# Preactivated convolutional attention: q and k rows in a ring of three buffers, three products per tile on ScalarE

## The edit

For k0, q0 and k_rest ScalarE makes three products in place of two, from row 1 on, and VectorE six taps in place of seven; row 0 has all nine taps on VectorE. For v it stays at two products. The first product is written into the convolved row's own buffer, the others one after the other into the tile's product buffer, from which a DMA adds each to the row. Convolved rows of q and k have a ring of three buffers in place of two, those of v four in place of three. ScalarE's wait for a free row buffer stands before the first product; VectorE no longer waits for one. A place in the u ring is free once ScalarE's three products of the row and VectorE's tap 5 of the row before are done. The first half of a row pair is convolved at the end of the odd row ahead of it, before that row's scores. ScalarE's order: the third product of k0 behind the first two pixel copies of k0, those of q0 and k_rest behind the squares of k0; the first two of k0 for row r + 3 behind the squares of k_rest and ahead of the row pair's copy, those of q0 and k_rest at the end of the step. The bias of k0 is made ahead of the other tiles'. The squares' discarded output goes to one buffer of four slots in place of two.

```diff
-FIRST_ON_DVE = 2
+PRODUCTS = {m: 3 if m in DVE_TILES else 2 for m in DVE_TILES + STAGE2}
+def products(m, r):
+    return 0 if m in DVE_TILES and r == 0 else PRODUCTS[m]
+def tap_count(m, r, k):
+    return sum(len(TAPS) - products(m, n) for n in range(r)) + k - products(m, r) + 1
+def made(m, r, n):
+    return sum(products(m, i) for i in range(r)) + n + 1
+def added(m, r, n):
+    return sum(products(m, i) - 1 for i in range(r) if products(m, i)) + n
...
-        conv = {"k0": two(0, 8), "q0": two(16, 4), "k_rest": two(24, 4), "q_rest": [conv_mem[:, 32:36]] * 2,
-                "v0": two(0, 8) + [conv_mem[:, 24:32]], "v_rest": two(16, 4) + [junk[0][:, :, :]]}
+        conv = {"k0": two(0, 8) + [result_slots[:, 0:8]], "q0": two(16, 4) + [result_slots[:, 8:12]],
+                "k_rest": two(24, 4) + [logits_mem[:, 0:4 * W].rearrange("p (s w) -> p s w", w=W)],
+                "q_rest": [conv_mem[:, 32:36]] * 3,
+                "v0": two(0, 8) + [conv_mem[:, 24:32], qk_mem[:, 2 * HEADS * W:].rearrange("p (s w) -> p s w", s=8)],
+                "v_rest": two(16, 4) + [conv_mem[:, 32:36], junk[:, :, :]]}
+        product_of = {"k0": product_mem[:, 0:8], "q0": product_mem[:, 8:12], "k_rest": product_mem[:, 12:16],
+                      "v0": product_mem[:, 0:8], "v_rest": product_mem[:, 8:12]}
+
+        def conv_of(m, r):
+            if m in STAGE1:
+                return conv[m][r % 3]
+            return conv[m][(r - 1) % 4] if r else conv[RING_OF[m]][(ROWS1 + r) % 3]
...
@@ GpSimd
-                pool.dma_start(first(m, r), second(m, r), accum_op=ALU.add).then_inc(second_added[m], DMA)
+            def add_product(m, r, n):
+                pool.wait_ge(product_made[m], made(m, r, n))
+                pool.dma_start(conv_of(m, r), product_of[m], accum_op=ALU.add).then_inc(product_added[m], DMA)
+            def add_products(tiles, r):
+                for n in range(1, max(PRODUCTS[m] for m in tiles)):
+                    for m in tiles:
+                        if n < PRODUCTS[m]:
+                            add_product(m, r, n)
...
@@ TensorE, by_pixels
                 if r % 2 == 0:
                     convolve_row_pair(r, 1)
                     to_pixels("q_rest", r, (0, 1))
+                elif r + 1 < ROWS1:
+                    convolve_row_pair(r + 1, 0)
                 make_scores(r)
...
@@ ScalarE, take_u: when a place of the u ring is free
-                            act.wait_ge(taps_done[tile], tap_count(step, k))
+                                if products(tile, row):
+                                    act.wait_ge(product_made[tile], made(tile, row, products(tile, row) - 1))
+                                row, k = (row - 1, 5) if products(tile, row) == 3 else (row, 2)
+                                act.wait_ge(taps_done[tile], tap_count(tile, row, k))
...
+            def free_conv(m, r):
+                if m in STAGE1:
+                    if r >= 3:
+                        used(act, m, r - 3)
...
+            def product(m, r, n):
                 g, i = first_set(m) + r, NAMES.index(m)
                 act.wait_ge(u_evac, u_count(g, m))
+                if n == 0:
+                    free_conv(m, r)
+                    to = conv_of(m, r)
                 else:
+                    tile, row, last = (m, r, n) if m in STAGE1 or added(m, r, n) > 1 else (RING_OF[m], ROWS1 - 1, PRODUCTS[RING_OF[m]])
+                    if added(tile, row, last) > 1:
+                        act.wait_ge(product_added[tile], DMA * (added(tile, row, last) - 1))
+                    to = product_of[m]
+                act.activation(to, u[m][:, g % 4, :, n:n + W], ACT.Identity, scale=taps[:, i, n:n + 1]).then_inc(product_made[m], 1)
...
@@ ScalarE, take_step
                 if r + 2 < ROWS1:
-                    end_products(DVE_TILES, r + 2)
+                    end_products(DVE_TILES[:1], r + 2)
                 take_u(groups[1])
                 take_pixels("k0", r, (2, 3))
...
                 take_u(groups[2])
...
                 take_pixels("q0", r, (0, 1))
                 if r + 1 < ROWS1:
                     square("k0", r)
+                if r + 2 < ROWS1:
+                    end_products(DVE_TILES[1:], r + 2)
...
                 take_u(groups[3])
                 take_pixels("k_rest", r, (0, 1))
                 if r + 1 < ROWS1:
                     square("q0", r)
...
                 take_u(groups[4])
...
+                square("k_rest", r)
+                if r + 3 < ROWS1:
+                    begin_products(DVE_TILES[:1], r + 3)
                 if r % 2 == 0:
                     take_row_pair(r, 1)
-                square("k_rest", r)
-                if r % 2 == 0:
                     take_pixels("q_rest", r, (0, 1))
                     square("q_rest", r)
+                elif r + 1 < ROWS1:
+                    take_row_pair(r + 1, 0)
+                if r + 3 < ROWS1:
+                    begin_products(DVE_TILES[1:], r + 3)
...
@@ VectorE, tap
-                if k == FIRST_ON_DVE:
-                    before = first(m, r)
-                    dve.wait_ge(second_added[m], DMA * (r + 1))
...
-                    elif r >= 2:
-                        used(dve, m, r - 2)
+                acc = conv_of(m, r)
+                if k == products(m, r):
+                    if k:
+                        dve.wait_ge(product_added[m], DMA * added(m, r, k - 1))
```

More of the change, by code:

```diff
@@ L206, in conv_preact_core @@
         logits = logits_mem[0:LQ, 0:HEADS * LK].rearrange("p (h n) -> p h n", h=HEADS)
-        junk = [sb(f"junk{n}", [P, OWN, W]) for n in range(2)]
+        junk = sb("junk", [P, OWN, W])
         result = sb("result", [P, 2, OWN, OUT_COLS])
-        second_mem = sb("second_mem", [P, 8, W])
+        product_mem = sb("product_mem", [P, 16, W])
         u_start = {m: PAD * sum(U_RING[n] * SLOTS[n] for n in STAGE1[:i]) for i, m in enumerate(STAGE1)}
@@ L271, in conv_preact_core @@
         u_ready, u_evac = sem("u_ready"), sem("u_evac")
-        first_made = {m: sem(f"first_made_{m}") for m in first_mem}
-        second_made = {m: sem(f"second_made_{m}") for m in first_mem}
-        second_added = {m: sem(f"second_added_{m}") for m in first_mem}
+        product_made = {m: sem(f"product_made_{m}") for m in PRODUCTS}
+        product_added = {m: sem(f"product_added_{m}") for m in PRODUCTS}
         taps_done = {m: sem(f"taps_done_{m}") for m in NAMES}
@@ L289, in conv_preact_core @@
         CONSTS, LATE_CONSTS, EXTRA_COPIES = 6, 3, 12
-        squares = [(m, r) for r in range(ROWS1) for m in STAGE1 if m != "q_rest" or r % 2 == 0]
+        squares = [(m, r, part) for r in range(ROWS1) for m in STAGE1 if m != "q_rest" or r % 2 == 0 for part in range(SLOTS[m] // 4)]
         squared_at = {square: n + 1 for n, square in enumerate(squares)}
@@ L296, in used @@
             engine.wait_ge(small_ready, small_index[m, r, SLOTS[m] // 2 - 1 if m != "q_rest" else 1] + 1)
-            engine.wait_ge(squared, squared_at[m, r])
+            engine.wait_ge(squared, squared_at[m, r, SLOTS[m] // 4 - 1])
         block = ctx.enter_context(nc.Block())
@@ L343, in copy_extra @@
                 for rows, to in sources:
-                    sp.dma_start(v_extra[r % 2][to:to + EXTRA], conv[tile][r % 3][rows[0]:rows[0] + EXTRA, rows[1]:rows[1] + OWN]).then_inc(
+                    sp.dma_start(v_extra[r % 2][to:to + EXTRA], conv_of(tile, r)[rows[0]:rows[0] + EXTRA, rows[1]:rows[1] + OWN]).then_inc(
                         extra_copied[r % 2], DMA)
@@ L399, in add_out @@
                 pool.dma_start(out[:, r], result[:, r % 2], accum_op=ALU.add).then_inc(out_stored[r % 2], DMA)
-            for r in range(ROWS1):
-                for m in DVE_TILES:
-                    add_second(m, r)
+            for r in range(1, ROWS1):
+                add_products(DVE_TILES, r)
             for r in range(2):
-                for m in STAGE2:
-                    add_second(m, r)
+                add_products(STAGE2, r)
             for r in range(ROWS2 + 1):
                 if r + 2 < ROWS2:
-                    for m in STAGE2:
-                        add_second(m, r + 2)
+                    add_products(STAGE2, r + 2)
                 if r == 1:
@@ L429, in _, with biases @@
             pe.wait_ge(weights_scaled, 2)
-            def biases(tiles, bank):
-                for i, m in enumerate(tiles):
+            def biases(tiles, bank, at=0):
+                for i, m in enumerate(tiles, at):
                     n, col, halves = TILES[m]
@@ L539, in by_pixels @@
                     to_pixels("q_rest", r, (0, 1))
+                elif r + 1 < ROWS1:
+                    convolve_row_pair(r + 1, 0)
                 make_scores(r)
-            first_conv(first_fills1)
+            first_conv(first_fills1[:2])
+            biases(STAGE1[1:], psum[:, 3, :], 1).then_inc(gn_pe, 1)
+            first_conv(first_fills1[2:])
+            pe.wait_ge(bias_ready, 4)
             for r in range(ROWS1):
@@ L654, in take_u @@
```

(130 more changed lines are left out.)

52 lines of the change are left out of this document (15 added, 37 removed).

## The program it belongs to

```python
qkv = jnp.einsum('oc,bchw->bohw', qkv_w, _gn(x))
qkv = jax.lax.conv_general_dilated(qkv, dw_w, window_strides=(1, 1), padding='SAME', feature_group_count=3 * c, ...)
q, k, v = jnp.split(qkv, 3, axis=1)
q, k, v = (t.reshape(b, HEADS, c, -1) for t in (q, k, v))
attn = jax.nn.softmax(jnp.einsum('bhcn,bhdn->bhcd', _l2norm(q), _l2norm(k)) * temperature, axis=-1)
out = jnp.einsum('bhcd,bhdn->bhcn', attn, v).reshape(b, c, h, w)
return x + jnp.einsum('oc,bchw->bohw', proj_w, out)
```

## The kernel as it stood

| | |
|---|---|
| time | 1799.81 us, median of 2 runs (1794.35 to 1805.27) |
| the profiled execution | 1802.12 us; span of its slowest core 1800.3 us |
| spans of the cores | 1779.5 to 1800.3 us, granted TensorE clock 0.932 to 0.949 |
| busy: VectorE, TensorE, ScalarE | 1571.8 us (87%), 1418.9 us (79%), 1065.2 us (59%) |
| chain of waits that ended last | TensorE 52%, ScalarE 23%, DMA 14%, VectorE 4% |
| q0 (GpSimd's queue): moved, share of 16 DMA engines | 104.87 MB, 30.1% |

### Profiler output for the unedited kernel

How to read it: one execution, slowest core, us unless ns; L and a number is a source line. 1 busy time by engine, 2 the same in 40 slices (tenths; PEclk the granted TensorE clock), 3 DMA queues, 4 the chain that set the end, 5 groups by cost and what they waited for, 6 DMA issues and landing times.

```text
span 1800.3 us, 25211 instructions; the slowest of 8 cores (1779.5 to 1800.3 us)
## 1 busy us (share of the span) xinstructions
PE 1418.9 (79%) x10058; PEld 784.1 (44%) x10058; DVE 1571.8 (87%) x1143; ACT 1065.2 (59%) x2329; POOL 126.6 (7%) x150
## 2 busy tenths in 40 slices
PE   0002687998998988978988888888878599999986
PEld 0001224454454444444444444444424366665664
DVE  5776496999999988998999999999886899999791
ACT  0000647777777776777777777777576365555441
POOL 0000000000000000000100000100000011111000
PEclk9999998999898888998999999999999899889997
DMA  9996554454463443733643543643455387777562
GB/s 313 339 338 219 131 144 99 107 157 96 110 158 86 120 115 78 170 82 100 165 98 100 158 106 100 160 104 100 135 165 120 86 193 183 187 172 176 139 121 44
DMA packets 40164, 259.78 MB, mean 144 GB/s; under 512 B 7184, under 2 KB 7568, under 8 KB 24176
## 3 DMA queue, kind: packets, MB, share of 16 engines
q0 software_dynamic: 20736, 104.87, 30.1%
q1 hardware_dynamic: 19312, 153.31, 25.7%
HBM read 147.00 MB, written 25.18 MB: 96 GB/s over the span
## 4 chain that ended last, share of the span: by engine, by line
PE 52%; ACT 23%; DMA 14%; issue 6%; DVE 4%; POOLq 0%; POOL 0%; SPq 0%; ACTq 0%; DVEq 0%
PE psum L465 15%; PE psum L488 10%; PE psum L470 8%; ACT junk L723 8%; DMA result<-second_mem 7%; DMA u_mem<-x_img 7%; PE psum L518 5%; ACT u_mem L679 5%; ACT second_mem L754 4%; PE psum L617 3%; PE psum L585 3%; PE psum L600 3%; ACT qk_mem L702 3%; ACT result L736 2%; PE psum L626 2%
## 5 line engine op out<-in xcount | busy, mean ns | idle before, releaser
L995 DVE SCALAR_TENSOR_TENSOR conv_mem<-u_mem,taps,conv_mem 128x2048 f32<-128x2048 f32 (+1 forms) x747 | 1208.7, 1690 | 5.3 <-ACT u_mem L679 4.4
L465 PE MATMUL psum<-x_ring,w_main 128*128 128x512 f32 (+1 forms) x1104 | 434.8, 639 | 113.5 <-ACT u_mem L679 95.7
L679 ACT ACTIVATE u_mem<-psum,u_bias 128x512 f32<-128x512 f32 x382 | 241.7, 687 | 229.9 <-PE psum L470 229.9
L465 PEld LDWEIGHTS psum<-x_ring,w_main 128*128 128x128 f32 (+1 forms) x1104 | 137.3, 171 | 289.8 <-ACT u_mem L679 163.1
L470 PE MATMUL psum<-x_ring,w_rest 64*128 64x512 f32 (+1 forms) x1104 | 239.5, 645 | 0.0
L723 ACT ACTIVATE junk<-conv_mem 128x256 f32<-128x256 f32 x576 | 232.2, 425 | 0.2
L488 PE MATMUL psum<-u_mem,pair_diag 128*128 128x512 f32 x384 | 195.0, 663 | 35.3 <-ACT qk_mem L702 35.3
L518 PE MATMUL psum<-qk_mem 128*96 128x192 f32 x1024 | 190.5, 349 | 23.4 <-ACT qk_mem L702 23.4
L518 PEld LDWEIGHTS psum<-qk_mem 128*96 128x96 f32 x1024 | 176.5, 175 | 43.9 <-ACT qk_mem L702 27.2
L754 ACT ACTIVATE second_mem<-u_mem,taps 128x1024 f32<-128x1024 f32 (+1 forms) x114 | 168.7, 1510 | 38.1 <-DMA result<-second_mem 38.1
L510 PEld LDWEIGHTS psum<-ident,conv_mem 128*128 128x128 f32 x1152 | 126.0, 142 | 127.7 <-issue 99.0
(11 more groups left out here) (88 smaller groups left out, 994.5 us busy)
## 6 DMA issues: line engine op xcount, KB each, us to landing
x_ring<-x_k SPq DMA_DIRECT2D x34, 1536.0 KB, 8.6
u_mem<-x_img SPq DMA_DIRECT2D x23, 2048.0 KB, 19.7
result<-second_mem POOLq DMA_DIRECT2D x34, 1024.0 KB, 7.5
x_ring<-x_v SPq DMA_DIRECT2D x18, 1536.0 KB, 8.4
result<-second_mem POOLq DMA_DIRECT2D x34, 512.0 KB, 4.7
logits_mem<-second_mem POOLq DMA_DIRECT2D x32, 512.0 KB, 6.7
qk_mem<-second_mem POOLq DMA_DIRECT2D x14, 1024.0 KB, 11.3
out_dram<-x_own SPq DMA_DIRECT2D x16, 768.0 KB, 9.6
```

Source lines behind the costliest of these rows:

```text
L465: pe.matmul(to, w_main[:, col:col + width], x_ring[:, x_set % 2, s:s + 3:2, :], start=True, stop=False)
L679: ins = act.activation(rows, bank, ACT.Identity, bias=u_bias[:, i:i + 1])
L995: dve.scalar_tensor_tensor(acc, u[m][:, (g + dy) % 4, :, dx:dx + W], taps[:, i, k:k + 1], before, ALU.mult, ALU.add).then_inc(taps_done[m], 1)
```

## Forecast, written ahead of the run

The TensorE-ScalarE loop over two PSUM banks was taken to bound stage 1: 35.4 us a row against 35.6, 6 us over 31 rows, plus perhaps 5 us at the start, stage 2 unchanged, giving 1789 us (1745 to 1838).

## On the chip

Run time went up by 2.2%.

The changed kernel takes 1843.11 us (median) against 1801.88 before: the ratio is 1.0223, 95% interval 1.0192 to 1.0254. In the profiled executions the slowest core spans 1847.7 us against 1800.3.

What follows compares the result with a forecast made beforehand.

Steps and rivals of the forecast that it cites:

- VectorE was not what set the pace of stage 1: First stage: VectorE, busy 33.5 us a row, looks like the limit but is not; TensorE with ScalarE sets the pace.
- products ahead of the row pair's copy fill ScalarE's wait: First stage, ScalarE: products moved ahead of the copy fill most of its 3.9 us a row of waiting.
- ScalarE's ledger: ScalarE's time per first-stage row, work plus waits: 35.4 us after the change, against 35.6 before.
- TensorE's 31.3 us of work a row: TensorE's busy time per first-stage row, taken as a floor of 31.3 us that the change does not reach.
- The rival named with the forecast: First stage: early products make TensorE wait 2 us more a row, accumulating traffic adds; near 1850 us; slower by over 2%: 0.19.
- The start: Kernel start, where row 0 loses its ScalarE products and its DMA adds: a gain of perhaps 5 us.

## Looking back

### Why the prediction was wrong

Forecast were 1789 us and no change worth the name; measured were 1843 us, 2.2% slower than before.

**Right: VectorE was not what set the pace of stage 1.** The change took 50 us of 302 off VectorE in a stretch of 320 us, and the rows became longer. But it stood nearer to the limit than the forecast had it: on core 0 of the kernel before it was busy 312 of 320 us. With two products and the rest of the change it is busy 320 of 320 on six of the eight cores, and that variant gains 2%.

**Right: products ahead of the row pair's copy fill ScalarE's wait.** That wait went from 35.0 us to 0.7 in the stretch. With k0's products put back behind the copy, the kernel took 1897 us.

**Wrong: the step that failed is ScalarE's ledger, "26.3 + 4.3 busy, 4.3 waiting for the convolution and 0.5 for the row pair: 35.4 us".** It was the sum for a row of stage 1, against 35.6 before. It held ScalarE's wait for the 1x1 convolution at its old value while 4.3 us of work were put in front of it. The busy term came out a little lower than forecast (30.0 us a row, from 26.1, so the third products cost 3.9), but that wait rose to 5.4 us (47.5 us in 8.86 rows), and the row took 36.1 us in the stretch and 36.6 on average. (Before, the stretch has 9.08 rows and not 9, so the row there was 35.2 us and not 35.6.) ScalarE and TensorE hand two PSUM banks to and fro, and at 30 and 31 us of work in 36 neither has room: a long piece on one stops the other, which then delays the first at the next turn. The filled waits did not pay for the third product: ScalarE's waits fell from 9.2 to 6.1 us a row, 3.1 for 3.9 of work, and TensorE now waits 4.6 and 3.5 us in each pair of rows where its longest wait at the row pair had been 2.4. The loop as the reason is argued; the runs below show its price.

**Missed: the clock.** TensorE's 31.3 us of work a row were taken as given; it was 31.0 before and 31.4 in the changed kernel. Behind the 4.6 us wait TensorE is granted the half clock for 6.8 us, and the twelve matmuls of a row pair take 8.0 us in place of 5.35. Over 900 us of stage 1 a core of the changed kernel spends 119 us (125 on the chip of the result) at 1.2 GHz, against 78 before and 82 with two products. The Trainium skill ("TensorE: Matmul & The Clock Gate", in "Part 1: The HAM clock gate") states that activity is what releases TensorE's throttle and that the throttled state is the default; this trace agrees, with the half clock setting in 3 us after the start of the 4.6 us wait.

**The main cause is ScalarE's time for the third product, 3.9 us a row (26.1 to 30.0 us busy), in its loop with TensorE.** Three runs show it. Without the third product the kernel took 1754 us, 0.9805 of the one before, and two rows fell from 73.3 us (72.3 on another chip) to 67.3. With all three products kept, but 2.4 us a row of other ScalarE work left out (six of the eight squares of k0), it took 1745 us beside 1833 for the change on the same chip, and two rows fell from 72.3 to 66.7. So the time that it takes counts, not that it is a product. These two runs do not tell the amount of work from the length of ScalarE's longest stretch without a copy out of PSUM (3.3 us of squares and 2.2 us of products), as both shorten that stretch too; moving only the 2.2 us of products elsewhere took 1855 us, but brought a new wait of ScalarE for the adds, 10.7 us in 320. And with the third product made but its DMA add left out, it took 1828 us, 1.0227 of before, with two rows at 72.3: the accumulating traffic, which went from a DMA share of 0.47 to 0.76, is not the cause.

The ledger of TensorE closes on this, per two rows, by the sums over rows 2 to 30. From two products to three (on two chips) its idle time rises from 6.9 to 10.3 us and the time that its matmuls run at the half clock from 5.6 to 8.7 us, of which half is lost: 3.3 + 1.6 = 4.9 us, and measured are 72.3 - 67.3 = 5.0. Against the kernel before, on its four cores with no time at a clock between half and full, idle time rises from 8.8 to 10.3 and half-clock matmuls from 6.4 to 8.7: 1.5 + 1.2 = 2.7 us, measured 72.3 - 69.7 = 2.6. So TensorE's waits are a little over half of the loss and its slower clock the rest.

**The rival named with the forecast hit the time, partly by luck, and half of the mechanism.** It had TensorE waiting 2 us a row more and the traffic adding to it, near 1850 us. The waits are there, but TensorE's idle time rose by 0.7 us a row only (0.8 on the second chip); the rest is its clock, which the rival did not have. The place ahead of the row pair's copy is a gain, moving the small third products away from behind k0's squares made it slower (1855 us, two rows 74.1), and the traffic costs nothing.

**The start** was forecast to give 5 us. The first 1x1 convolution does begin 5 us sooner, but the scores of row 0 begin 3.6 us later (295.5 us against 291.9). The nine taps of row 0 on VectorE are not the reason: with two products per tile and the same nine taps these scores begin at 282.9 us, and with the third product made, on the same chip, at 292.1 to 294.8. So the third products cost the start some 10 us; where was not followed.

**Open:** what puts TensorE at a granted clock of 0.81. On the chip of the result the clock records hold stretches at 0.81, mostly of 6 to 15 us, and these set the cores apart: over 900 us of stage 1, six cores of the changed kernel have 120 to 170 us of them and take 73.2 to 73.7 us for two rows, two have none and take 72.3 and 72.5. TensorE's long waits are the same on all of them (22 to 26 over 3 us). In the kernel before, two cores have 133 us and take 70.5 and 70.6, the four with none 69.6 to 69.8. So on cores with none the change costs 2.7 us for two rows, and about 0.8 of the 3.5 us goes with this clock. It comes and goes with the chip: the same changed kernel on a second chip had none, and took 1.0057 of the kernel before (1.0012 to 1.0102), whose cores there had mean clocks down to 0.88 and were not traced. Whether an order of ScalarE's work without a long stretch would keep the third product for less was not tried.

### What to carry to other kernels

An engine that nobody waits for is the wrong one to relieve, and the engine that takes over its work has to be judged by the loop it stands in: in two engines that pass PSUM banks to each other, ScalarE 83% and TensorE 87% busy, taking 2.4 us a row from ScalarE gave back 2.8, whatever idle time the rows still showed (added work on TensorE was not tried). An idle time that a ledger carries over unchanged from the old profile is a guess; look for the longest stretch in which the loaded engine serves no bank (here 3.3 us of squares and 2.2 us of products) and see if the other has that much work in hand. That shows where a wait will fall, not that moving the work cures it. And price a TensorE wait of several microseconds with the slower matmuls behind it.

### What the runs showed of the hardware

- A long wait of TensorE was paid again in its clock: 8.0 and 7.7 us for twelve 128x512 matmuls behind a 4.6 us wait, 5.35 us without. Long waits are not all of it: the kernel before has 7 of over 3 us and 78 us at 1.2 GHz in 900 us, the variant with two products 2 and 82.
- Taking 2.4 us a row from ScalarE gave back 2.8 us a row, more than one for one; beside it the waits over 3 us went from 26 to 1 and the time at 1.2 GHz from 119 to 66 us.
- Stretches at a granted clock of 0.81 cost a pair of rows 0.7 to 1.4 us: 73.2 to 73.7 us on six cores that had 120 to 170 us of them in 900, 72.3 and 72.5 on two that had none.
- 63 MB more of accumulating DMA within SBUF (104.87 to 167.79 MB on GpSimd's queue) left the loads of the 1x1 convolution's input as they were: 8.0 us from issue to landing after, 8.6 before.
